# Half 1's self attention moved between two passes of cross attention, its last maxima into a free PSUM bank, the chunk steps into two banks of their own

## The edit

Half 1's 64 self units and the set of maxima that belongs last leave the loop, which now has 80 steps; the units of half 0 stay in it. The units of half 1 run as 32 groups behind the first pass of cross attention, through the same banks, PR buffers and products as cross units, with accumulators of their own (six in turn over banks 6 and 7 in place of four). The last set's maxima are taken in bank 7 during the first pass, one block behind every fourth unit. In the loop, chunk steps alternate between banks 5 and 6, maxima alone take banks 0 to 2, the units use one pair of banks (3 and 4) in place of two, and half 0's closing steps use banks 3 and 4. The closing steps stand at d = 59 to 72 (60 to 78 before). Matmuls on zeros are added: one in each step up to d = 23, two in each from d = 60. Half 1's closing steps run behind its self groups. VectorE takes exponentials only from cross group 126 on (from 18 before), 29 groups in place of 41; in the first pass and the self groups there are none.

```diff
-SETS, PER_SET, LEAD = 6, 16, 22
+SETS, PER_SET, LEAD = 6, 16, 24
...
+PRE, PRE_UNITS = 5, 32
...
-HALF_STEPS = dict(back0=60, back1=61, attn_t=64, project=66, norm_t=71, query=73, norms=78)
-
-LATE_STEPS = dict(back0=2, back1=5, attn_t=8, project=11, norm_t=17, query=20, norms=24, weights0=27, weights1=30, weights2=33)
+HALF_STEPS = dict(back0=59, back1=60, attn_t=62, project=64, norm_t=67, query=69, norms=72)
+
...
-GROUPS = 2 * 2 * 2 * KT
-
-
-LAG = 2
+SELF_FIRST, SELF_GROUPS = 2 * KT, 32
+SELF_LAST = SELF_FIRST + SELF_GROUPS
...
+        def accumulator(g):
...
+            if is_self(g):
+                return 1 + 2 * (g - SELF_FIRST) // SELF_GROUPS
+            n = cross_index(g) // (2 * KT)
+            return n + 2 if n else 0
...
-            return g % 9 == 2 and 18 <= g and g + 16 < GROUPS and not 195 <= g < 204
+            c = cross_index(g)
+            return g >= SELF_LAST and c % 9 == 2 and 126 <= c and g + 16 < GROUPS and not 195 <= c < 204
...
-                if n % 18 in PERIOD[1] and scored >= 2 * act + 5 or scored >= 2 * act + 8:
+                at = (n - 2 * SELF_GROUPS) % 18
+                if n < 2 * SELF_LAST + 48:
+                    place = n % 2 == 0 and scored >= 2 * act + 5
+                else:
+                    place = at in PERIOD[1] and scored >= 2 * act + 5 or scored >= 2 * act + 8
+                if place:
...
-            for d in range(SETS * PER_SET):
+            for d in range(PRE * PER_SET):
                 events += [("block", d, 0), ("block", d, 1)]
                 if d >= PER_SET and d % PER_SET == 2:
                     events.append(("neg", d // PER_SET - 1))
-                if step_behind(d):
-                    events.append(step_behind(d))
-                events += [(name, 0) for name, at in HALF_STEPS.items() if at == d]
-            return events + [("neg", SETS - 1)]
-
-        RING = ring_events()
-        RING_PLACE = {event: n for n, event in enumerate(RING)}
+            return events
...
+        def pass_events():
+
+            events = [("neg", PRE - 1)]
+            for x_ in range(PRE, SETS):
+                events += [("block", d, slot) for d in range(PER_SET * x_, PER_SET * x_ + PER_SET) for slot in range(2)]
+                events.append(("neg", x_))
+            return events
+
+        EARLY, LATER = ring_events(), pass_events()
+        RING_PLACE = {event: n for n, event in enumerate(EARLY + LATER)}
...
+        def later_behind(n):
+
+            return LATER[(n - 3) // 4] if n >= 3 and n % 4 == 3 and (n - 3) // 4 < len(LATER) else None
...
+        def ring_bank(*event):
+
+            return RING_PLACE[event] % 3 if RING_PLACE[event] < len(EARLY) else 7
...
+        CHUNK_PLACE = {event: n for n, event in enumerate(CHUNK_STEPS)}
...
+        def chunk_bank(kind, c):
...
+            return 5 + CHUNK_PLACE[(kind, c)] % 2
...
-            return 7 if h else ring_bank(name, 0)
...
+            if h:
+                return 6
+            return 4 if name in ("back1", "project", "query") else 3
...
-                b = 3 + 2 * (u % 2)
-                act.activation(PR[:, u % 8, :, lo:HALF], ps[:, b:b + 2, lo:HALF], ACT.Exp).then_inc(s["self_exp"], 1)
+                act.activation(PR[:, u % 8, :, lo:HALF], ps[:, 3:5, lo:HALF], ACT.Exp).then_inc(s["self_exp"], 1)
...
-            for d in range(SETS * PER_SET):
+            for d in range(PRE * PER_SET):
...
-                if unit_behind(d) >= 0:
+                if 0 <= unit_behind(d) < PRE_UNITS:
                     self_unit(unit_behind(d))
-            for u in range(SETS * PER_SET - LEAD, SETS * PER_SET):
-                self_unit(u)
...
-                act.activation(PR[:, (2 * ring + k) % 8, :, :], ps[:, b:b + 2, :], ACT.Exp, bias=BIAS0, scale=NATURAL).then_inc(s["x_exp"], 1)
...
+                b, at = 2 * (n % 3), (2 * ring + k) % 8
+                if is_self(g):
+                    x_, qb, kt, p = self_group(g - SELF_FIRST + PRE_UNITS // 2)
+                    lo = first_query(qb, kt)
+                    act.activation(PR[:, at, :, lo:HALF], ps[:, b:b + 2, lo:HALF], ACT.Exp).then_inc(s["x_exp"], 1)
+                else:
+                    act.activation(PR[:, at, :, :], ps[:, b:b + 2, :], ACT.Exp, bias=BIAS0, scale=NATURAL).then_inc(s["x_exp"], 1)
...
-                dve.wait_ge(s["self_pv"], (8, 16, 32, 48)[n])
-                qb, hh = divmod(n, 2)
-                dve.tensor_copy(OT[:, hh, halves[qb]], ps[:, 7, :]).then_inc(s["self_out"], 1)
+                dve.wait_ge(s["self_pv"], 8 * n + 8)
+                dve.tensor_copy(OT[:, n, halves[0]], ps[:, 7, :]).then_inc(s["self_out"], 1)
...
-            for d in range(SETS * PER_SET):
-                i, qt, high, n = max_block(d)
...
-                if d in (42, 58, 90):
-                    set_out((42, 58, 90).index(d))
-            dve.wait_ge(s["m_reduced"], reduced("block", SETS * PER_SET - 1, 1))
-            late_maxima(SETS - 1)
-            negatives(SETS - 1)
-            neg_rows(SETS - 1)
-            quantise_weights()
-            set_out(3)
+                if d in (42, 58):
+                    set_out((42, 58).index(d))
...
+            dve.wait_ge(s["k_lo"], NCH + 1)
             check_bound(0)
+            set_reduced(PRE - 1)
+            for event in LATER:
+                if event[0] == "neg":
+                    if event[1] >= PRE:
+                        set_reduced(event[1])
+                    neg_rows(event[1])
+                else:
+                    maximum(event[1], event[2])
+            quantise_weights()
+            for a in range(3):
+                pass_out(a)
             for a in range(2):
...
                     pe.wait_ge(s["key_rem"], 2)
+                elif at < len(EARLY):
+                    pe.wait_ge(s["m_reduced"], at - 2)
                 else:
-                    pe.wait_ge(*freed_by(RING[at - 3]))
-                return at % 3
+                    pe.wait_ge(s["m_reduced"], at)
+                return ring_bank(*event)
...
+            def chunk_ring(*event):
+
...
+                    pe.wait_ge(*((s["k_full"], 1), (s["v_copied"], 1))[at])
+                else:
+                    pe.wait_ge(*chunk_freed_by(*CHUNK_STEPS[at - 2]))
+                return chunk_bank(*event)
...
-            def block_scores(d):
+            def block_scores(d, slot):
...
                 i, qt, high, n = max_block(d)
-                for slot in range(2):
-                    at = ring("block", d, slot)
-                    mm(ps[:, at, 0:n], QQ[term_rows(slot), qt // 4, i, qt % 4 * P:qt % 4 * P + P],
-                       KS[term_rows(slot), i, HALF * high:HALF * high + n], start=True, stop=True).then_inc(s["m_scores"], 1)
+                at = ring("block", d, slot)
+                mm(ps[:, at, 0:n], QQ[term_rows(slot), qt // 4, i, qt % 4 * P:qt % 4 * P + P],
+                   KS[term_rows(slot), i, HALF * high:HALF * high + n], start=True, stop=True).then_inc(s["m_scores"], 1)
...
+            def self_scores(u):
...
+                if u % PER_SET == 0:
+                    pe.wait_ge(s["neg_rows"], 16 * 2 * SPARTS * (u // PER_SET + 1))
+                if u:
+                    pe.wait_ge(s["self_exp"], u)
+                unit_scores(u // 2, u, 3).then_inc(s["self_ready"], 1)
...
-                    ring(f"back{a}", 0)
+                    pe.wait_ge(s["self_exp"], PRE_UNITS)
...
-                if h == 0:
-                    ring("query", 0)
                 mm(ps[:, half_bank(0, h, "query"), :], w_q[:], XT[:, halves[h]], start=True, stop=True).then_inc(s["xq_ready"], 1)
...
-                    if h == 0:
-                        pe.wait_ge(ln[1]["norm"], 1)
-                        ring("norm_t", 0)
...
-                block_scores(d)
+                for slot in range(2):
+                    block_scores(d, slot)
...
-                if unit_behind(d) >= 0:
-                    unit_and_products(unit_behind(d))
-            first = SETS * PER_SET - LEAD
-            for u in range(first, first + 2):
-                unit_and_products(u)
-            neg_rows(SETS - 1)
-            for u in range(first + 2, SETS * PER_SET):
-                unit_and_products(u)
-            for g in range(SETS * PER_SET // 2 - LAG, SETS * PER_SET // 2):
-                self_products(g)
+                u = unit_behind(d)
+                if 0 <= u < PRE_UNITS:
+                    self_scores(u)
+                if u % 2 and 1 <= u // 2 <= PRE_UNITS // 2:
+                    self_products(u // 2 - 1)
+                if d < LEAD:
+                    keep_warm(1, 3)
+                elif d > HALF_STEPS["back0"]:
+                    keep_warm(2, 7)
...
+                if (g, k) == (SELF_FIRST, 0):
+                    pe.wait_ge(s["neg_rows"], 16 * 2 * SPARTS * SETS)
...
-                if n == 1:
-                    pe.wait_ge(s["self_exp"], SETS * PER_SET)
...
+                if is_self(g):
```

(148 more changed lines are left out.)

76 lines of the change are left out of this document (29 added, 47 removed).

## What the kernel has to compute

```python
x = x + self_attn(layernorm(x), ...)    # 1024 x 1024, causal, 16 heads
x = x + cross_attn(layernorm(x), ctx)   # 1024 x 6404, 16 heads
x = x + ffn(layernorm(x))               # fake-quantised, 128 -> 384 -> 128

scores = einsum('bqhd,bkhd->bhqk', Q, K) / sqrt(8)
attn = softmax(where(causal, scores, -inf))      # self
weights = softmax(einsum('btnh,bfnh->bnft', k, q / sqrt(8)))   # cross
```

## The kernel as it stood

| what | value |
|---|---|
| median of 3 runs | 1094.44 us (1093.25 to 1098.4) |
| profiled execution: its time, its span | 1087.1 us, 1085.1 us |
| busy over the span: PE, DVE, ACT, POOL | 933.1, 785.4, 826.8, 84.9 us |
| mean granted TensorE clock | 0.894 |
| cross exponentials on ACT (L781) | 734, busy 682.9 us |
| self exponentials on ACT (L741) | 96, busy 76.5 us, mean 811 ns |
| self score blocks on PE (L1352) | 192, mean 433 ns |
| from 60 to 310 us, PE at the chunk's key (L1269) waiting for kmax of DVE (L891) | 20.4 us in 9 waits |

### Its profile

The page is one execution under the profiler, slowest core; times in us unless marked ns, Lnnn a source line. Parts: engine busy times, 40 slices in busy tenths (PEclk is TensorE's granted clock), DMA queues, the critical chain, the costliest instruction groups (busy, mean ns, idle before and its releaser), DMA issues.

```text
span 1085.1 us, 16156 instructions
## 1 busy us (share of the span) xinstructions
PE 933.1 (86%) x6285; PEld 232.3 (21%) x6285; DVE 785.4 (72%) x1167; ACT 826.8 (76%) x945; POOL 84.9 (8%) x102
## 2 busy tenths in 40 slices
PE   7767788889798999999999988999999999999623
PEld 3323332212221111111111111111111111111302
DVE  6343346557224899999999964899999999992587
ACT  4424344245697999999999998999999999999140
POOL 5444332010010000000000000000000000000100
PEclk9756775658999999999999999999999999999766
DMA  3621212010013111111101111011111111110000
GB/s 88 177 77 51 75 31 55 2 36 9 2 38 52 33 28 29 30 28 29 33 25 34 30 29 29 24 34 28 29 30 34 28 29 34 28 25 1 0 0 20
DMA packets 54170, 37.77 MB, mean 35 GB/s; under 512 B 10428, under 2 KB 52864, under 8 KB 54080
## 3 DMA queue, kind: packets, MB, share of 16 engines
q1 hardware_dynamic: 51384, 31.60, 11.7%
q0 software_dynamic: 1632, 4.92, 1.7%
q10 hardware_dynamic: 1072, 0.15, 0.1%
HBM read 28.71 MB, written 7.87 MB: 34 GB/s over the span
## 4 chain that ended last, share of the span: by engine, by line
DVE 43%; PE 40%; issue 8%; ACT 7%; POOL 1%; DMA 0%; SPq 0%; POOLq 0%; DVEq 0%; ACTq 0%
PE ps L1393 17%; DVE YB L1088 8%; DVE KS L1091 8%; DVE KS L1094 8%; PE ps L1604 8%; DVE YB L1097 5%; ACT PR L781 5%; DVE KS L1077 4%; PE ps L1352 3%; DVE mx L983 2%; PE ps L1382 2%; PE ps L1278 2%; PE ps L1269 2%; DVE ps L981 1%; PE ps L1385 1%
## 5 line engine op out<-in xcount | busy, mean ns | idle before, releaser
L781 ACT ACTIVATE PR<-ps 128x1024 f32<-128x1024 f32 x734 | 682.9, 1086 | 28.4 <-PE ps L1604 27.1
L1393 PE MATMUL ps<-PR,VC 128*18 128x512 f32 x2936 | 389.0, 602 | 0.5 <-ACT PR L781 0.5
L1604 PE MATMUL ps<-QQ,KX 50*128 50x512 bf16 x1632 | 284.5, 387 | 38.4 <-DVE KS L1077 10.7
L1604 PEld LDWEIGHTS ps<-QQ,KX 50*128 50x128 bf16 x1632 | 71.8, 93 | 449.6 <-ACT PR L781 365.6
L1077 DVE TENSOR_SCALAR KS<-ps 128x1024 int32<-128x1024 f32 x82 | 100.0, 1220 | 33.1 <-PE ps L1604 33.0
L741 ACT ACTIVATE PR<-ps 128x1024 f32<-128x1024 f32 (+3 forms) x96 | 76.5, 811 | 52.6 <-PE ps L1385 32.8
L1088 DVE SCALAR_TENSOR_TENSOR YB<-KS 128x1024 f32<-128x1024 f32 x82 | 96.8, 1221 | 24.7 <-PE ps L1393 24.7
L981 DVE CUSTOM_DVE_ANT_0 ps<-ps,cmask 128x512 f32<-128x512 f32 (+3 forms) x128 | 60.5, 513 | 73.3 <-PE ps L1352 73.2
L1091 DVE SCALAR_TENSOR_TENSOR KS<-YB 128x1024 f32<-128x1024 f32 x82 | 96.5, 1217 | 0.0
L1094 DVE SCALAR_TENSOR_TENSOR KS<-KS,YB 128x1024 f32<-128x1024 f32 x82 | 96.4, 1217 | 0.0
L1097 DVE SCALAR_TENSOR_TENSOR YB<-KS 128x1024 f32<-128x1024 f32 x82 | 96.4, 1216 | 0.0
(11 more groups left out here) (166 smaller groups left out, 544.4 us busy)
## 6 DMA issues: line engine op xcount, KB each, us to landing
KX<-ctx_k_parts SPq DMA_DIRECT2D x128, 72.0 KB
KX<-ctx_k_parts SPq DMA_DIRECT2D x128, 48.0 KB
ctx_k_parts<-cpart POOLq DMA_DIRECT2D x24, 192.0 KB, 3.1
C<-in_ctx SPq DMA_DIRECT2D x12, 256.0 KB, 4.4
KX<-ctx_k_parts SPq DMA_DIRECT2D x128, 24.0 KB
QQ<-q_parts SPq DMA_DIRECT2D x36, 64.0 KB
q_parts<-part SPq DMA_DIRECT2D x4, 384.0 KB, 2.8
self_k_parts<-kpart SPq DMA_DIRECT2D x4, 192.0 KB, 3.2
```

Of the source, the lines that this page charges most:

```text
L781: act.activation(PR[:, (2 * ring + k) % 8, :, :], ps[:, b:b + 2, :], ACT.Exp, bias=BIAS0, scale=NATURAL).then_inc(s["x_exp"], 1)
L1393: last = mm(ps[32 * c:32 * c + 18, bank, lo:HALF], window, rows[c // 2][:, c % 2, lo:HALF], start=start and e == 0, stop=bool(stop and e = ...
L1604: last = mm(ps[:, b + a, :], KX[head_rows(a), j % 3, 2 * e + k, at:at + P], QQ[head_rows(a), qb, 4 * hb + 2 * e + k, :], start=True, stop= ...
```

## On the chip

Run time went down by 3.3%.

| | before | changed |
|---|---|---|
| median of four runs | 1093.85 us (1083.38 to 1098.4) | 1056.02 us (1053.68 to 1058.03) |
| ratio, 95% interval | | 0.9667 (0.9594 to 0.9739) |
| span of the profiled execution | 1085.1 us | 1056.2 us |
| half 0's closing chain begins | 191.7 us | 148.7 us |
| first and last cross exponential start | 294.2, 1000.9 us | 195.8, 971.6 us |

The account below looks back on a forecast made before the run. Up to 294 us the order of work in three shared PSUM banks was taken to bind, then ACT. Cross attention starting 88 us earlier and 75 us of added work gave 1094 - 88 + 75 = 1081 us, range 1059 to 1106.

Parts of the forecast that it names:

- the loop's saving: In the loop before half 0's closing chain: own banks save 20 us, warming matmuls about 10, so the chain begins near 162.
- The listed wait: In the loop, TensorE's waits for kmax: chunk steps with their own banks take 20 us of them out.
- From the closing chain to the first cross exponential: Half 0's closing chain up to cross attention: 13 steps instead of 18, no half 1 units, about 44 us instead of 52.
- What was added behind the start: Work added on ACT after cross attention starts: 64 self units and 24 cross units, 75 us together.
- The 64 self units: Half 1's self units, moved behind the start of cross attention: they add about 52 us on ACT.
- The 24 units that ScalarE took over from VectorE: Cross units that VectorE no longer takes: they add 24 x 0.94 = 23 us on ACT.
- The base: Whole kernel before the change: 1094 us, from which the sum started.
- The path to the other side: Loop keeps its pace through chunk step latency: chain near 190 us, cross attention at 234, time 1109 us; slower had chance 0.22.

## Afterwards

### Why the prediction had the direction right and the size wrong

**The main cause.** The kernel became faster because the steps that prepare the context (turn, key, value, norm) now alternate between two PSUM banks, while before TensorE had to wait ahead of nearly every one of them until the step ahead had been read. With the changed kernel cut back to one bank for these steps (and without its matmuls on zeros), half 0's closing chain (the steps that end in its cross queries) began at 187.6 us and the time was 1094.6 us, beside 1085.6 us for the kernel before on the same chip; with two banks, also without zeros, it began at 145.2 us and the time was 1052.4 us, beside 1094.1 us. The move of half 1's self attention, the larger part of the edit, contributed no gain: alone it measured 1099.1 us beside 1094.1 us for the kernel before, a ratio of 1.0089 (1.0017 to 1.0161). The loop's part alone, with half 1 left where it was, measured 1035.0 us, 21 us faster than the whole change.

**The term that failed: the loop's saving.** The prediction took 20 us for the banks, which is what the list of waits gave for TensorE at the key step waiting for a maximum, and 10 us for the matmuls on zeros, so that the chain would begin near 162 us. Measured were 43.1 us (191.8 to 148.7 us). The banks are worth 45 to 49 us (with zeros 193.8 to 148.7, without 194.2 to 145.2).

The listed wait was one link of a chain of matmul, read, matmul: the chain of work shows value, turn and norm waiting for the reader of the step ahead as well, with blocks issued in the gaps, and from 60 to 90 us all of them ran at the lower clock (0.50). One chunk took 11.6 us there before and 5.7 to 5.9 us after. The clock had a part in it: a key step took 2.04 us at 0.50 and about 1.12 us after, and the four matmul steps of a chunk together 5.8 and 3.2 us. By that estimate 2.6 of the 5.8 us per chunk are shorter matmuls and the rest waits that now overlap; no run held the clock down with two banks, so this split is not shown. The listed wait itself fell from 20.4 to 6.2 us, a third of what the chain gained. The list also began at 60 us, like the 129 us that the prediction counted from the first chunk (the piece at 63.4 us is the fifth chunk's copy); over the whole run the same wait is 26.8 us in 12 waits.

A new wait stands in the way of more: with the loop at its new pace, TensorE once waits 9.8 us for the load of the context; what its removal would give was not tried. The zeros gave nothing: without them the chain began 3.5 us earlier and the time was 1052.4 us, not told apart from 1056.0 us by the ratios to before (0.9656 and 0.9667, each within about 0.007).

**The clock followed the work.** From 60 to 90 us it stood at 0.50 with the shared banks, with zeros in every step, and at 0.92 with two banks and no zeros: the lower level and nearly the upper of 1.2 and 2.4 GHz. With one bank and no zeros it was 0.50 as well. The Trainium skill says in "TensorE: Matmul & The Clock Gate", section "Loop structure matters more than you think", that the loop nest determines whether matmuls stay warm. The trace agrees in this: 148 matmuls in those 30 us with two banks and no zeros, 75 with the shared banks and zeros. It differs in the kind of wait: the example in that section of the Trainium skill has a wait for a DMA and marks a copy out of PSUM as harmless, while here TensorE waited for readers of PSUM. The same page of the Trainium skill tells, under "HAM oscillation — how this bites in real kernels", of a kernel to which PSUM double-buffering gave no further gain (126.6 and 125.5 us); here a second bank gave 42 us, because readers of PSUM were what TensorE waited for.

**From the closing chain to the first cross exponential.** 44 us were forecast, 47.1 us measured; without zeros it took 42.7 us. The closeness is in part luck: the cross queries were back after 41.8 us, less than forecast, and the 5.4 us from there to the first exponential, 4.74 of them a gap with nothing to wait for in the profile, were put at nothing.

**What was added behind the start.** 75 us were forecast, 69.1 us measured. The 64 self units took 54.9 us against 52: ScalarE was busy for 50.4 of them and waited for TensorE's scores in the rest. The 24 units that ScalarE took over from VectorE were put at 24 x 0.94 = 23 us, and 14 us are left for them. The sum forgot that ScalarE also loses most of its gaps there: 0.916 us per unit in the first pass without VectorE (186.8 us for 204), so 18 units take 16.5 us, against 16 x 0.943 = 15.1 us for the same 18 with VectorE's two (0.943 from 212 units in 200 us before). That is 1.4 us for each of VectorE's twelve groups, 17 us in all by this estimate, which leaves 3 us open.

**The base.** The sum started from the median of 1094 us. The profiled execution of the kernel before spanned 1085.1 us, and by spans the change is worth 28.9 us against 13 forecast. Of these 16 us the loop's term missed 13 and the added work 6, and the closing chain, longer than forecast, took 3 back. The other 9 us of the miss by medians are the differences between the two profiled executions and their medians (6.8 and 2.0 us).

**The path to the other side.** The prediction named a loop that keeps its pace because its limit is the latency of a chunk's steps and not the banks: chain near 190 us, 1109 us. That is what the move alone did: chain at 194.2 us, 1099.1 us. The price was somewhat high. The condition set latency against the banks, but the two are one limit: with one bank the latencies of a chunk's steps add up end to end, with two they overlap in part.

**The move by itself.** From the kernel with the loop's part alone to the whole change, the first cross exponential went from 243.7 to 195.8 us (47.9 us earlier) and the cross exponentials grew from 702.8 to 775.8 us (73.0 us longer). Work went from a stretch where ScalarE was busy 11.9 of 30 us (150 to 180 us, with half 1 in place) into one where it is busy without a gap. The two kernels differ also in the banks of the self units, the places of the closing steps and the zeros beside them. Which part of the 21 us is due to these, to VectorE's twelve groups or to the self units was not tried alone.

### What to carry to other kernels

Count how many events one loop step puts into a shared turn of buffers: where that number equals the number of buffers, each kind of event meets itself and is single-buffered, whatever the depth looks like. Size such a fix by the whole chain of steps that repeats, at the clock that the denser work will get, not by the one wait that the profile lists for it (20.4 us here, for a gain of 43). Before moving work into a stretch to shorten another, price it on the engine that binds there: the 64 moved units took 54.9 us behind a pass in which ScalarE has no gap.

### What the runs showed of the hardware that was not expected

Extra matmuls on zeros did not raise TensorE's clock where the loop waited on its readers: with the shared banks, one in each of the first 24 loop steps left it at 0.50 from 60 to 90 us, as it was without them. Removing the waits did: 0.92 with two banks and no zeros. And at the lower clock the closing chain was no slower: without zeros TensorE stood at 0.50 from 150 to 180 us and the chain reached the first cross exponential in 42.7 us, with zeros it stood at 0.84 and the chain took 47.1 us. With zeros 4.1 us of the path are the zero matmuls themselves, so what the higher clock alone is worth there is not shown. Most of the 4.4 us lie behind the chain: until the cross queries were back it took 41.8 us with zeros and 40.5 without, and from there TensorE started 4.74 us later with zeros and 1.56 us later without. With the shared banks the pair is 4.70 and 1.54 us. What fills that gap the profile does not show.
